# A sync-queue copy ahead of the spreads, expert ranks from all pairs at once, early memsets and a last reciprocal row in a free tile: attention with routed experts on 8 cores

## What was changed

Four things. In the sync queue the spread of the next pair's first head moves behind `dup_o`, and so behind the loads of `wqk`, `wu` and the gates too, from iteration 1 on. The ranks of the experts, 22 small instructions and memsets in three groups, become one subtraction over all pairs and one comparison with a constant tile `tie` at step 2, and the routing softmax moves ahead of the fourth projection's low part. GpSimd's memsets of iteration 0 move ahead of the first weight splits, and the first split of `wv` waits for VectorE's last variance. The last head's reciprocals go into the memory of `csum`, which is free once `ct_ready` is signalled, so that their load no longer waits for the head before to be normalised.

```diff
--- before.py
+++ after.py
@@ -24,6 +24,7 @@
 HD = 64
 LN_EPS = 1e-5
 MASKED = 3.0e38
+TINY = float(np.finfo(np.float32).tiny)
 
 
 NX, FB = 8, 4
@@ -88,6 +89,7 @@
         res = prb[QB - 1][:, 0:NQ].rearrange("p (t e) -> p t e", e=P)
         nmax, rsum, rinv, r_st = sb("nmax", [P, 8]), sb("rsum", [P, 4, QB]), sb("rinv", [P, 4, QB]), sb("r_st", [P, 2, P])
         r_bc = sb("r_bc", [P, NQ])
+        r_last = csum[:, :, :].rearrange("p f h -> p (f h)")
 
         PT = 4 * 512 + 4 * 256
         pT_hi = [sb(f"pT_hi{i}", [P, PT], F32R) for i in range(2)]
@@ -115,6 +117,7 @@
         logit, prob, rank = (sb(n, [P, QB, NX], scope=setup) for n in ("logit", "prob", "rank"))
         r_stat = sb("r_stat", [P, 3, QB], scope=setup)
         beats = sb("beats", [P, QB, NX, NX], scope=setup)
+        tie = sb("tie", [P, NX, NX], scope=setup)
         gate = sb("gate", [P, NX + 1, QB], scope=setup)
         setup.close()
         vv = [vv0, sb("vv1", [P, KB, GH, P], F32R)]
@@ -135,7 +138,7 @@
         routed, r_step, shifted, exped, gate_done, gT_ready, gT_sb, gT_out = (
             sem("routed"), sem("r_step"), sem("shifted"), sem("exped"), sem("gate_done"), sem("gT_ready"),
             sem("gT_sb"), sem("gT_out"))
-        rb_done = sem("rb_done")
+        rb_done, tie_made = sem("rb_done"), sem("tie_made")
         ld_wqk, ld_wv, ld_wu, ld_w1, ld_w2 = (sem(f"ld_{n}") for n in ("wqk", "wv", "wu", "w1", "w2"))
         ld_g = [sem("ld_g_even"), sem("ld_g_odd")]
         wqk_scaled, wqk_hi_done, wqk_lo_done = sem("wqk_scaled"), sem("wqk_hi_done"), sem("wqk_lo_done")
@@ -148,6 +151,7 @@
         v_ready, v_hi, v_lo = sem("v_ready"), sem("v_hi"), sem("v_lo")
         s_ready, max_done, exp_done, rec_done, r_row, r_out, ld_r = (
             sem("s_ready"), sem("max_done"), sem("exp_done"), sem("rec_done"), sem("r_row"), sem("r_out"), sem("ld_r"))
+        ld_r_last = sem("ld_r_last")
         t_ready, t_hi, t_lo = sem("t_ready"), sem("t_hi"), sem("t_lo")
         o_ready, o_norm, o_hi, o_lo, o_dup, out_ready = (
             sem("o_ready"), sem("o_norm"), sem("o_hi"), sem("o_lo"), sem("o_dup"), sem("out_ready"))
@@ -376,7 +380,7 @@
                 nxt = it + 1 < PAIRS
                 if it:
                     load_w2(it)
-                if nxt:
+                if it == 0:
                     spread(it + 1, 0)
                 if it + 2 < PAIRS:
                     load_wqk(it + 2)
@@ -384,6 +388,8 @@
                     load_wu(it)
                     load_gates(it + 1)
                     dup_o(2 * it - 1)
+                if it and nxt:
+                    spread(it + 1, 0)
                 if nxt:
                     load_w1(it + 1)
                 if it % 2 and it // 2 + 2 < GROUPS:
@@ -416,6 +422,11 @@
             nc.gpsimd.affine_select(out=ident[:, :], in_=ident[:, :], compare_op=ALU.not_equal, fill=1.0,
                                     base=0, pattern=[[-1, P]], channel_multiplier=1).then_inc(made, 1)
 
+            nc.gpsimd.memset(tie[:, :, :], 0.0).then_inc(tie_made, 1)
+            pool.wait_ge(tie_made, 1)
+            nc.gpsimd.affine_select(out=tie[:, :, :], in_=tie[:, :, :], compare_op=ALU.is_gt, fill=TINY,
+                                    base=0, pattern=[[1, NX], [-1, NX]], channel_multiplier=0).then_inc(tie_made, 1)
+
             def split_wqk(pair):
                 pool.wait_ge(ld_wqk, 16 * (pair + 1))
                 nc.gpsimd.tensor_scalar(wqk_raw[:, 0, :], wqk_raw[:, 0, :], QK_SCALE, 1.0, ALU.mult, ALU.mult
@@ -509,9 +520,6 @@
 
             for h in range(2):
                 nc.gpsimd.memset(q_zd[h][:, 0, :].bitcast(F32), 0.0).then_inc(made, 1)
-            split_wqk(0)
-            split_wv(0)
-
             for t in (*pT_hi, *pT_lo):
                 nc.gpsimd.memset(t[:, 2048:PT].rearrange("p (k q) -> p k q", q=256)[:, 2:4, 0:P].bitcast(F32), 0.0
                                  ).then_inc(made, 1)
@@ -519,6 +527,9 @@
                 nc.gpsimd.memset(t[:, 0:2048].rearrange("p (k q) -> p k q", q=512)[:, 2:4, 0:P].bitcast(F32), 0.0
                                  ).then_inc(made, 1)
             nc.gpsimd.memset(csum[:, :, :], 0.0).then_inc(made, 1)
+            split_wqk(0)
+            pool.wait_ge(var_done, 3)
+            split_wv(0)
             split_wqk(1)
 
             mine = slice(0, HD)
@@ -644,6 +655,11 @@
                 if head:
                     act.wait_ge(o_norm, head)
                 nc.scalar.dma_start(r_bc[:, :], recip_rows[head:head + 1, :].to_broadcast([P, NQ])).then_inc(ld_r, 16)
+
+            def load_last_recip():
+                act.wait_ge(r_out, 16 * HEADS)
+                act.wait_ge(ct_ready, 1)
+                nc.scalar.dma_start(r_last, recip_rows[HEADS - 1:HEADS, :].to_broadcast([P, NQ])).then_inc(ld_r_last, 16)
 
             for n in range(3):
                 project_hi(n)
@@ -687,8 +703,10 @@
                             value_hi(n)
                         if kind == "h" and n not in put_off(it, u):
                             hidden_hi(n)
-                    if unit % QB == 3:
+                    if unit % QB == 3 and unit < UNITS - 1:
                         load_recip(unit // QB)
+                    if unit == UNITS - 2:
+                        load_last_recip()
 
             for half in HALVES:
                 last_pair_hi(HEADS - 1, half)
@@ -836,17 +854,14 @@
                 step(nc.vector.reciprocal(r_stat[:, 2, :], r_stat[:, 1, :]))
                 step(nc.vector.tensor_tensor(prob[:, :, :], prob[:, :, :], over_experts(2), ALU.mult))
 
-            def route_compare(experts):
-                for e in experts:
-                    mine = prob[:, :, e:e + 1]
-                    last = nc.vector.memset(beats[:, :, e, e], 0.0)
-                    if e > 0:
-                        last = nc.vector.tensor_tensor(beats[:, :, 0:e, e], mine.to_broadcast([P, QB, e]), prob[:, :, 0:e],
-                                                       ALU.is_gt)
-                    if e < NX - 1:
-                        last = nc.vector.tensor_tensor(beats[:, :, e + 1:NX, e], mine.to_broadcast([P, QB, NX - 1 - e]),
-                                                       prob[:, :, e + 1:NX], ALU.is_ge)
-                step(last)
+            def route_compare():
+
+                square = [P, QB, NX, NX]
+                dve.wait_ge(tie_made, 2)
+                step(nc.vector.tensor_tensor(beats[:, :, :, :], prob[:, :, :].unsqueeze(2).to_broadcast(square),
+                                             prob[:, :, :].unsqueeze(3).to_broadcast(square), ALU.subtract))
+                step(nc.vector.tensor_tensor(beats[:, :, :, :], beats[:, :, :, :],
+                                             tie[:, :, :].unsqueeze(1).to_broadcast(square), ALU.is_ge))
 
             def route_gates():
                 step(nc.vector.tensor_reduce(rank[:, :, :], beats[:, :, :, :], AX.X, ALU.add))
@@ -874,6 +889,7 @@
             row_max(1)
             value_lo(3)
             row_max(2)
+            route_softmax()
             project_lo(3)
             for it in range(PAIRS):
                 for u in range(STEPS):
@@ -884,16 +900,14 @@
                         row_max(unit + AHEAD)
                     if unit % QB == 1:
                         head_recip(unit // QB)
-                    if unit == 0:
-                        route_softmax()
                     for kind, n in late:
                         if kind == "v":
                             value_lo(n)
                     if u == 2 and it:
                         head_norm(2 * it - 1)
                     transposed_lo(unit)
-                    if it == 0 and u < 3:
-                        route_compare(((0, 1, 2), (3, 4, 5), (6, 7))[u])
+                    if it == 0 and u == 2:
+                        route_compare()
                     if it == 0 and u == 3:
                         route_gates()
                     if it == 0 and u == 6:
@@ -920,9 +934,9 @@
             for i, half in enumerate(HALVES):
                 dve.wait_ge(o_ready, HEADS + i)
                 if i == 0:
-                    dve.wait_ge(ld_r, 16 * HEADS)
+                    dve.wait_ge(ld_r_last, 16)
                     dve.wait_ge(o_lo, HEADS - 1)
-                nc.vector.tensor_tensor(o_n[:, half], ps[:, HALF_BANKS[i], half], r_bc[:, half], ALU.mult).then_inc(o_norm, 1)
+                nc.vector.tensor_tensor(o_n[:, half], ps[:, HALF_BANKS[i], half], r_last[:, half], ALU.mult).then_inc(o_norm, 1)
             for half in HALVES:
                 last_pair_lo(HEADS - 1, half)
             for i, half in enumerate(HALVES):
```

## What the kernel has to compute

```python
def attn(x):                       # causal, 16 heads of 64
    q, k, v = (x @ w_q), (x @ w_k), (x @ w_v)          # each reshaped to (bs, n, 16, 64)
    dot = einsum('bqhd,bkhd->bhqk', q / 8, k), masked to the lower triangle
    return einsum('bhqk,bkhd->bqhd', softmax(dot), v).reshape(bs, n, 1024) @ w_u + b_u

def ffn(x):                        # 8 experts, the best 2 of each token
    xn = (x - mean(x)) * rsqrt(var(x) + eps) * gamma + beta
    probs = softmax(xn @ Wr + br)
    scores, idx = top_k(probs, 2)
    full = [relu(xn @ W1[e] + b1[e]) @ W2[e] + b2[e] for e in 8]
    c = relu(b1) @ W2 + b2
    return x + sum over the 2 chosen of scores * (full[e] - c[e] + c.sum(experts))

xn = layernorm(x);  out = x + attn(xn) + ffn(xn)       # x: (4, 1024, 128), float32
```

## Baseline

| | |
|---|---|
| time, median of 3 (lowest to highest) | 250.43 us (248.54 to 255.19) |
| span of the profiled execution, slowest core (core 3) | 247.9 us |
| spans of the 8 cores | 239.1 to 247.9 us, mean granted clock 0.972 to 0.944 |
| busy on core 3 | PE 220.1 us (89%), DVE 193.7 (78%), ACT 172.8 (70%), POOL 161.8 (65%) |
| chain that ended last, by engine | PE 38%, DVE 17%, POOL 11%, DMA 10%, issue 10% |
| `o<-o` copies (`dup_o`) in that chain | 5% of the span |
| copies of `spread`, each | 0.6 to 0.8 us to issue; 3.2 / 4.6 / 8.5 us from issue to landing (min / median / max) |

### Its profile

How to read it: one execution, slowest core, us unless ns; L and a number is a source line. 1 busy time by engine, 2 the same in 40 slices (tenths; PEclk the granted TensorE clock), 3 DMA queues, 4 the chain that set the end, 5 groups by cost and what they waited for, 6 DMA issues and landing times.

```text
span 247.9 us, 4140 instructions; the slowest of 8 cores (239.1 to 247.9 us)
## 1 busy us (share of the span) xinstructions
PE 220.1 (89%) x1255; PEld 188.2 (76%) x1255; DVE 193.7 (78%) x410; ACT 172.8 (70%) x361; POOL 161.8 (65%) x218
## 2 busy tenths in 40 slices
PE   6298949999979998999999989999699988998854
PEld 6177738789868896889698969887588867897843
DVE  2978897989884988697878988698739797889443
ACT  2357939777976898778975997589557894897110
POOL 3729736697679948985799769967586648345000
PEclk9779968999999999999999999999799999999795
DMA  4539074644793199418933685267721894402011
GB/s 121 113 90 189 3 148 94 167 151 115 156 256 91 42 198 245 100 56 191 247 84 94 123 244 129 82 132 193 189 66 42 189 228 86 137 21 87 0 42 42
DMA packets 18517, 30.88 MB, mean 125 GB/s; under 512 B 2524, under 2 KB 7360, under 8 KB 18496
## 3 DMA queue, kind: packets, MB, share of 16 engines
q1 hardware_dynamic: 16064, 26.40, 45.1%
q10 hardware_dynamic: 2432, 4.23, 6.2%
HBM read 14.32 MB, written 0.31 MB: 59 GB/s over the span
## 4 chain that ended last, share of the span: by engine, by line
PE 38%; DVE 17%; POOL 11%; DMA 10%; issue 10%; ACT 7%; SPq 5%; ACTq 0%; POOLq 0%; DVEq 0%
PE ps L1027 12%; DMA o<-o 5%; PE ps L1007 5%; PE ps L994 5%; PE ps L948 4%; PE ps L950 4%; PE ps L949 4%; DVE pT_lo L781 3%; SPq L346 3%; DVE prb L770 3%; DVE hid_lo L756 2%; POOL k_lo L499 2%; DMA k_c<-k_hi 2%; ACT pT_hi L621 2%; DVE xn L735 2%
## 5 line engine op out<-in xcount | busy, mean ns | idle before, releaser
L770 DVE CUSTOM_DVE_ANT_0 prb<-ps,mask 128x1024 f32<-128x1024 f32 (+1 forms) x64 | 52.3, 818 | 22.0 <-PE ps L994 19.9
L621 ACT ACTIVATE pT_hi<-ps 128x256 fp32r<-128x256 f32 (+1 forms) x96 | 47.9, 516 | 25.4 <-PE ps L1007 25.0
L610 ACT ACTIVATE prb<-prb,nmax 128x1024 f32<-128x1024 f32 (+1 forms) x64 | 53.1, 829 | 14.9 <-DVE nmax L770 13.5
L781 DVE TENSOR_TENSOR pT_lo<-ps,pT_hi 128x256 fp32r<-128x256 f32 (+1 forms) x96 | 54.3, 593 | 10.0 <-ACT pT_hi L621 9.0
L1007 PE MATMUL ps<-ident,prb 128*128 128x128 f32 x320 | 48.0, 274 | 0.4 <-DVE pT_lo L781 0.4
L1007 PEld LDWEIGHTS ps<-ident,prb 128*128 128x128 f32 x320 | 38.5, 141 | 6.7 <-issue 0.8
L1027 PE MATMUL ps<-pT_hi,vv 128*128 128x256 f32 (+2 forms) x120 | 39.3, 343 | 0.0
L1027 PE MATMUL ps<-pT_lo,vv 128*128 128x256 f32 (+2 forms) x120 | 38.1, 339 | 0.0
L756 DVE SCALAR_TENSOR_TENSOR hid_lo<-h_st,rb,hid_hi 128x512 fp32r<-128x512 f32 x32 | 30.1, 947 | 0.0
L994 PE MATMUL ps<-k_hi,q_zd 128*128 128x256 f32 (+1 forms) x96 | 29.6, 362 | 0.7 <-DVE nmax L770 0.7
L994 PE MATMUL ps<-k_c,q_zd 128*128 128x256 f32 (+1 forms) x96 | 29.3, 360 | 0.0
(11 more groups left out here) (146 smaller groups left out, 487.5 us busy)
## 6 DMA issues: line engine op xcount, KB each, us to landing
w_raw<-w SPq DMA_DIRECT2D x16, 256.0 KB, 4.7
r_bc<-recip_rows ACTq DMA_DIRECT2D x16, 256.0 KB, 3.6
q_zd<-q_hi SPq DMA_DIRECT2D x15, 256.0 KB, 3.2
k_c<-k_lo SPq DMA_DIRECT2D x15, 256.0 KB, 4.9
k_c<-k_hi SPq DMA_DIRECT2D x15, 256.0 KB, 5.2
g_bc<-gate_rows SPq DMA_DIRECT2D x9, 256.0 KB, 4.4
q_zd<-q_lo SPq DMA_DIRECT2D x16, 128.0 KB, 3.2
o<-o SPq DMA_DIRECT2D x14, 128.0 KB, 3.5
```

The lines of the kernel that those rows point to most:

```text
L610: nc.scalar.activation(v, v, ACT.Exp, bias=nmax[:, m], scale=-1.0, accum_out=rsum[:, head % 4, slot:slot + 1]).then_inc(exp_done, 1)
L621: nc.scalar.activation(pT_view(pT_hi[head % 2], unit, c), chunk_view(unit, c), ACT.Copy).then_inc(t_hi, 1)
L770: nc.vector.tensor_tensor_reduce(prb[slot_of(unit)][:, :], score_view(unit), mask[:, NK - n:NK], 1.0, MASKED, ALU.add, ALU.min, nmax[:, m] ...
L781: nc.vector.tensor_tensor(pT_view(pT_lo[head % 2], unit, c), chunk_view(unit, c), pT_view(pT_hi[head % 2], unit, c).bitcast(F32), ALU.subt ...
```

## Measured

The kernel now needs 4.0% more time.

| | before | after |
|---|---|---|
| time, median of 5 (lowest to highest) | 249.84 us (247.27 to 255.19) | 261.81 us (258.19 to 262.61) |
| ratio, 95% interval | | 1.0395 [1.0272, 1.0518] |
| spans of the 8 cores | 239.1 to 247.9 us | 250.4 to 258.3 us |
| mean granted clock of the cores | 0.944 to 0.973 | 0.923 to 0.965 |

The kernel is slower by 4%. Medians are over all runs and ratios over the undisturbed ones alone; the kernel with the old queue had too few of those for a ratio, so their times are given one by one.

The account below looks back on a forecast made before the run. TensorE was taken to bound the long middle, latency chains the start and end. 2 + 2.1 + 2.3 + 2.5 - 5.4 = 3.5 us, about 5 with clock and other cores' copy waits: 245.5 us, 8 in 10 between 240 and 251.

Parts of the forecast that it names:

- the cost of the late spread: Middle, six iterations: TensorE stalls 2 us per iteration, 1.08 us of it absorbed, about 0.9 us net each, 5.4 us lost.
- the sum: Iteration 2: high part ready at 89.9 us; copy, four issues and 3.5 us landing give 96.2, scores want it at 94.24.
- the clock would help: Slow cores, clock lower after idle stretches: with other cores' longer copy waits, it brings the gain from 3.5 to about 5 us.
- The gain from the copy: Middle: the odd head's output copy costs 5.0 us of waits in three iterations; about 2.5 us can go.
- the waits of about 1 us for the low part: Middle: 1.08 us where the copy is in time, absorbed in TensorE's 2 us stall for the spread.
- The strongest way to the other side: Middle: late spreads under full queues, nothing absorbed, 2.5 us or more in six iterations, 15 against 9 saved, about 256 us; slower chance 0.07.
- The two ends: Start and end, latency chains where the change acts most plainly: 2 us off at start, 2.1 for ranks, 2.3 at end.
- the four operations of VectorE on the normalised input: Start: they take 4.13 us beside GpSimd; with GpSimd held back until the variance, 2 us off.
- The two wide instructions for the ranks: Ranks: they cost 0.4 us later, against 2.5 us gained in iteration 0.
- TensorE's two waits for reciprocals in the first iterations: Iteration 0: TensorE idle 3.42 us until VectorE reaches the reciprocal, other cores about 1.4; 2.5 us taken as gain.
- the wait of the last normalisation: End: it waits 2.5 us for its reciprocals, which can now be there before it; 2.3 us off.
- All three other parts: Start, ranks and end, outside the sync queue: gains of 2, 2.1 and 2.3 us.

## Review

### Why the prediction was wrong

The forecast was 245.5 us, faster by 5 us; the time rose from 249.84 to 261.81 us.

**The main cause.** The spread, four copies between partitions that the first scores of the next head pair need, was moved behind the copy of the odd head's output in the sync queue. That copy waits until the odd head is normed and its high part is made, and a queue issues in order. So the spread inherited that wait. TensorE stood still for it in six iterations, 17.3 to 20.0 us in sum on each of the eight cores, and behind 38 of these 48 waits it ran on at half clock for some 3 to 6 us. Moving the spread one place forward, ahead of the copy but still behind the loads of weights and gates, took the changed kernel from a ratio of 1.0395 to 0.954 [0.9453, 0.9626], 236.45 us. The queue's new order alone, on the kernel before, cost 7.0%; with the old order put back and the rest of the change kept, the loss was gone.

**The mechanism was seen, its price was not.** The step that failed is the cost of the late spread. The prediction named this very wait, worked it out as 2 us per iteration, and netted it to 0.9 us in each of six, 5.4 us. The middle of the kernel, from the first output projection to the last, in fact grew from 151.9 to 167.5 us, 15.6 us, and it holds only five of the six waits. Three things make up the difference.

- *The wait was mis-sized.* It is 2.9 to 3.3 us on average, not 2. The prediction let the last copy land 3.5 us after its issue; the chain shows 4.48 us for it in iteration 2, and 7.2 us from the issue of the odd head's copy to the landing of the spread, where the sum had 6.3. The profile before had a median of 4.6 us from issue to landing for these copies, and a number near its minimum of 3.2 was taken. With 4.6 the same sum gives a wait of 3.1 us.
- *The clock behind the wait was left out, and with the wrong sign.* The prediction said that the clock would help. On the slowest core after the change the trace shows TensorE at a granted clock of 1.00 for 21.7 us of unbroken work and at 0.50, which is 1.2 GHz, for almost 6 us behind a wait of 2.69 us. From one output projection to the next that core took 26.17 us before and 30.17 after. Its idle time there grew from 1.20 to 2.69 us, since the new wait swallowed a shorter one, and its busy time from 24.97 to 27.48 us, 2.51 us more for the same work: almost as much as the wait itself. Over the whole middle its busy time grew by 11.2 us and its idle time by 8.9; by the medians of the eight cores it was 6.6 and 8.7, because on six cores the clock stayed at 1.00 behind 10 of the waits. With the wait partly filled by matmuls whose results nobody uses, 2.3 us each time, the spread landed no earlier, the clock of the cores was 0.970 to 0.996 instead of 0.923 to 0.965, the middle shrank from 167.5 to 159.5 us, and the ratio fell from 1.0395 [1.0272, 1.0518] to 1.0163 [1.0084, 1.0242]. So 7 to 8 of the 15.6 us were the clock, the rest the standstill. The Trainium skill, "TensorE: Matmul & The Clock Gate", section "HAM oscillation — how this bites in real kernels", describes a loop in which each wait for a DMA sends the clock to half and the next tile starts cold. The lower clock behind all six waits of the slowest core agrees with that; the 10 waits of 2.58 to 2.83 us with 1.00 behind them do not.
- *The gain from the copy was small.* The wait for the copy of the odd head did go, as forecast, and the waits of about 1 us for the low part were absorbed, also as forecast. Both together had been 6.5 to 10.2 us on a core, against the 17.3 to 20.0 us of the new wait and the clock behind it.

**The strongest way to the other side came nearest, partly by luck.** The prediction's rival was a late spread with 2.5 us or more in each of six iterations and nothing absorbed, 15 us lost and 9 saved, about 256 us; a slowdown of over 2% had a chance of 0.07. Its 15 us fit the 15.6 of the middle, but not for its reason: the waits were longer, the shorter waits were absorbed after all, and the clock, which it did not have, took as much again. The measured 261.81 us lie above it too, also because the ends gave back 5.8 us and not 9. A wait that sits in every iteration, and is priced from a landing time with a spread of 3.2 to 8.5 us, deserved far more than 0.07.

**The two ends came out near the forecast.** With GpSimd's memsets early and its split of `wv` held back, the four operations of VectorE on the normalised input took 1.11 to 1.56 us against 1.68 to 4.13; the prediction took 2 us, and on five of the eight cores there was only 0.5 to 1.0 us to win. The Trainium skill, "SBUF — State Buffer", section "Who interferes with whom", says that VectorE and GpSimd share one pair of ports as an exclusive lock, which such scalar operations of VectorE can take. On one core they took 2.10 us beside a busy GpSimd before and 1.11 us beside an idle one after, which agrees with it. The two wide instructions for the ranks took 1.04 us, where the prediction had 0.4. TensorE's two waits for reciprocals in the first iterations fell from 2.5 to 4.8 us on the eight cores to 2.0. The stretch behind the last projection shrank from 23.2 to 19.6 us, 3.6, where the prediction had 2.3 for the wait of the last normalisation. That wait, 1.8 to 2.5 us on the eight cores, is gone; some 2 us of the 3.6 are TensorE's busy time, 16.0 us before and 13.9 after by the medians, as its clock in this stretch had been 0.78 to 0.92 and is 0.95 to 0.99. All three other parts are worth 3.1%, 7.7 us, by the ratios with and without them under the new queue, give or take some 4 us; the prediction had 6.4.

**What those parts are worth seems to depend on the queue.** With the order of the queue put back and these parts kept, no gain was clear of the noise: 243.63 us beside 245.85 to 249.35 of the kernel before on one chip, 246.98 and 247.98 beside 245.17 to 248.32 on another. The wait for the odd head's copy grew to 4.3 to 13.1 us there, and GpSimd still waited 12.8 to 16.0 us for `wqk`. With the loads ahead of the spread and the spread ahead of the copy, GpSimd waits 5.0 to 5.8 us for `wqk`, TensorE does not wait for the copy, and the kernel is faster than the one before by 4.6%. That the earlier loads of `wqk`, rather than the later issue of others in the queue, are what makes the copy timely was not tested by itself.

### What to carry to other kernels

In a queue that issues in order, a transfer inherits every wait of those ahead of it. Before moving one back, write down when the last thing that the ones ahead wait for is ready, add the issue times and the median landing, and compare with the moment at which the consumer stands ready; the order that ran fastest here, at 236.45 us, has the loads whose buffers are long free at the front, and the transfer with the nearest deadline ahead of the one that waits longest; what the loads alone give was not measured. Price a new wait of TensorE at up to twice its length where the trace shows the clock at half behind such waits: over the middle of this kernel 8.7 us of added idle time came with 6.6 us of added busy time, and with 11.2 us to 8.9 on the slowest core.

### What the hardware showed

- The clock fell to 0.50 behind 38 of 48 waits of 2.5 to 5.9 us and stayed there for some 3 to 6 us of busy work; behind the other 10, of 2.58 to 2.83 us, it stayed at 1.00. On the slowest core a wait of 2.69 us so cost 2.51 us more of busy time. Filling 2.3 us of each wait shortened the middle of the kernel by 8.0 us, with the spread as late as ever.
- A float32 matmul of 128 by 128 against 128 columns shows as two instructions of 0.117 us at full clock, so that 20 of them last 4.63 us.
